# Order of the first blocks and weights, and the number of output row buffers, in an attention kernel with a gate

## The chip, the cores and the metric

The kernel runs on all 8 cores of one Trainium2 chip. Each core runs the same program on its own rows. The metric is the time of the slowest core, in microseconds (us) on the device.

## What is computed

From an input x of 8192 rows by 2048, the reference computes a layer norm, attention of 16 heads of 128 with a sliding window of 1024 and a soft cap, a gate from a binarised weight, and adds their product to x:

```
xn = layernorm(x)
q, k, v = xn @ Wq.T, xn @ Wk.T, xn @ Wv.T            # 16 heads of 128
s = 30 * tanh((q @ k.T / sqrt(128)) / 30)            # key j for query i: 0 <= i - j < 1024
attn = softmax(s) @ v @ Wo.T
bw = where(W >= 0, 1, -1) * mean(|W|, axis=1)
y = x + attn * silu(xn @ bw.T + bias)
```

## The kernel before

Core c owns 1024 rows and also reads the 1024 rows ahead of them, which the window needs as keys. `xs` holds these 2048 rows: rows 0 to 1023 are those ahead, rows 1024 to 2047 its own. They are handled as 16 blocks of 128 rows.

Pair 0. SyncE loads block t into one of six buffers (`xbuf`, L151), the seventh block once the first is normalised, and so on. VectorE takes mean and variance (L513 to L518). ScalarE makes 1/sqrt of the variance with Ln and Exp (`rstd`, L439, L441). POOL makes the second factor (L202) and the normalised block in bf16 (`xn_tm`, L207, a ring of four). TensorE transposes it in 16 pieces (`x_transpose`, L290), and ScalarE evicts it in two halves into `xn_fm` (`x_evict`, L446). Between the transposes TensorE computes the 20 tiles of pair 0 (a pair is two heads): T = 0 to 15 are, for each group of four blocks, two V tiles (L308, two blocks each) and two K tiles (L298, four blocks each), and T = 16 to 19 are the four Q tiles (L317), which read own rows only. A transpose stands behind each of the tiles 0 to 11. The results go through two PSUM banks (`pr_ps`), evicted by ScalarE.

Weights are loaded by POOL (`load`, L198), 2 MB of f32 in memory each, cast to 1 MB of bf16 in a ring of five (`wring`). An issue of POOL stands between its other instructions: Wv behind block 0, Wk behind block 2, Wq behind block 8. A ring place is free again when the tiles that read it are done (`proj_mm`).

Four constants are loaded by ScalarE's queue (L432 to L435): the identity for the transposes, the masks, a matrix for means, and a column of ones or zeros. TensorE and VectorE wait for all four before anything else (`const_ld`).

The middle. For pairs 1 to 7 each of the 20 tiles is followed by a slice of the attention of the pair before. The gate stage then has 4 x 9 tiles (L406, L414), beside the attention of pair 7.

The output stage has 32 tiles (L427, 16 matmuls of 128x512). For tile n VectorE multiplies by the gate (`om`, L646), waits for the load of its 128x512 block of x (`xr`), adds it (`out_st`, L651), and SyncE stores it (L191). There are four `xr` and four `out_st` buffers. SyncE issues the load for tile n once tile n - 4 is added (L185), in turn with the stores:

Of the kernel before, what the change touches and what calls it, by code (L numbers as in the profile page):

```python
# [24 lines left out]
NW = 5  # L25
VP = 130

SEMS = (
    "const_ld", "x_st", "x_mv", "x_rstd", "x_nmr", "xn_done", "xtr_mm", "xev",
    "ones_set", "proj_mm", "ev_act", "ev_dve", "s_mm", "tanh_done", "exp_done", "mask_done",  # L30
    "pv_mm", "rc_done", "norm_done", "o_tr", "abs_row", "abs_sum", "diag_set", "sgn_done", "bias_half", "u_done",
    "th_done", "z_done", "out_done", "x_log",
)
SEM_RINGS = {"x_ld": NXB, "w_ld": NW, "bias_ld": 4, "nat_ld": 1, "xr_ld": 4, "y_st": 4}


def build_nc():
# [31 lines left out]
    nat = nc.alloc_sbuf_tensor("nat", [128, 1024], F32)  # L69
    asum = nc.alloc_sbuf_tensor("asum", [128, 2, 16], F32)  # L70
# [15 lines left out]
    xr = nc.alloc_sbuf_tensor_at("xr", [128, 4, 512], F32, offset=at(k_fm[1]))  # L86
# [22 lines left out]
    def T_out(n):  # L109
        return 196 + n  # L110

# [34 lines left out]

    def prog_sync(e):
        for t in range(16):
            if t >= NXB:
                e.wait_ge(S["xn_done"], t - NXB + 1)  # L150
            e.dma_start(out=xbuf[t % NXB][:], in_=xs[t * 128:(t + 1) * 128, :]).then_inc(R["x_ld"][t % NXB], 16)  # L151
# [28 lines left out]
        for n in range(32 + 2):  # L180
            if n < 32:
                ob, tc = n // 8, n % 8
                if n >= 4:
                    e.wait_ge(S["out_done"], n - 3)
                e.dma_start(out=xr[:, n % 4], in_=xs[1024 + tc * 128:1024 + tc * 128 + 128,  # L185
                                                    ob * 512:ob * 512 + 512]).then_inc(R["xr_ld"][n % 4], 16)
            if n >= 2:
                m = n - 2
                ob, tc = m // 8, m % 8
                e.wait_ge(S["out_done"], m + 1)  # L190
                e.dma_start(out=y[tc * 128:tc * 128 + 128, ob * 512:ob * 512 + 512],  # L191
                            in_=out_st[:, m % 4]).then_inc(R["y_st"][m % 4], 16)
# [3 lines left out]
    def prog_gpsimd(e):  # L196
        def load(n, src):
            e.dma_start(out=w_tile(n), in_=src.rearrange("p a b -> p (a b)")).then_inc(R["w_ld"][n % NW], 16)  # L198

        for t in range(16):  # L200
            e.wait_ge(S["x_rstd"], t + 1)
# [3 lines left out]
            if t >= NXT:  # L205
                e.wait_ge(S["xtr_mm"], t - NXT + 1)
# [69 lines left out]
    def prog_tensor(e):  # L276
        e.wait_ge(S["const_ld"], 16 * 4)
# [7 lines left out]
        def x_transpose(t):  # L285
            e.wait_ge(S["xn_done"], t + 1)
            if t >= 2:
                e.wait_ge(S["xev"], 2 * (t - 1))
            for dk in range(16):
                m = e.transpose(tp(t)[:, dk * 128:dk * 128 + 128],  # L290
                                xn_tm[:, t % NXT, dk * 128:dk * 128 + 128], ident[:])
            m.then_inc(S["xtr_mm"], 1)
# [73 lines left out]
        for t in range(4):  # L366
            x_transpose(t)
        for T in range(20):
            nb, i = T // 4, T % 4
# [4 lines left out]
            if T == 16:  # L374
                e.wait_ge(R["w_ld"][w_q(0) % NW], w_val(w_q(0)))
            if T < 16 and i < 2:
                e.wait_ge(S["xev"], 8 * nb + 4 * i + 4)
                v_tile(0, T, 2 * nb + i)
            elif T < 16:
                k_tile(0, T, i - 2, nb)  # L380
            else:
                q_tile(0, T, (T - 16) % 2, (T - 16) // 2)
            if T < 12:
                x_transpose(4 + T)
        for g in range(1, NG):
            for t in range(20):
# [13 lines left out]
                attention(g - 1, t)  # L400
        for ob in range(4):
# [29 lines left out]
    def prog_scalar(e):  # L431
        e.dma_start(out=ident[:], in_=identh).then_inc(S["const_ld"], 16)  # L432
        e.dma_start(out=tri[:], in_=trih).then_inc(S["const_ld"], 16)
        e.dma_start(out=meanm[:], in_=meanh).then_inc(S["const_ld"], 16)
        e.dma_start(out=vcol_sb[:], in_=vcol).then_inc(S["const_ld"], 16)  # L435

        def rstd(t):
            e.wait_ge(S["x_mv"], t + 1)
            e.activation(mv[:, t, 2:3], mv[:, t, 5:6], AF.Ln).then_inc(S["x_log"], 1)  # L439
            e.wait_ge(S["x_log"], t + 1)  # L440
            e.activation(mv[:, t, 3:4], mv[:, t, 2:3], AF.Exp, scale=-0.5).then_inc(S["x_rstd"], 1)  # L441

        def x_evict(t):
            e.wait_ge(S["xtr_mm"], t + 1)
            for half in range(2):
                e.copy(xn_fm[:, 8 * half:8 * half + 8, t * 128:t * 128 + 128],  # L446
# [17 lines left out]
        rstd(0)  # L464
        for t in range(4):
            rstd(t + 1)
            x_evict(t)
        for T in range(20):
            e.wait_ge(S["proj_mm"], T + 1)
            nb, i = T // 4, T % 4  # L470
            if T < 16 and i < 2:
                j = 2 * nb + i
                e.copy(v_aug[0][:, 2 * j:2 * j + 2, :, 0:128],
                       pr_ps[:, T % 2].rearrange("p (c h d) -> p c h d", c=2, h=2)).then_inc(S["ev_act"], 1)
            elif T < 16:
                e.copy(k_fm[0][:, i - 2, nb * 512:nb * 512 + 512], pr_ps[:, T % 2]).then_inc(S["ev_act"], 1)
            else:
                oc, qb = (T - 16) % 2, (T - 16) // 2
                e.copy(q_fm[0][:, oc, qb * 512:qb * 512 + 512], pr_ps[:, T % 2]).then_inc(S["ev_act"], 1)
            if T < 12:  # L480
                if T + 5 < 16:
                    rstd(T + 5)
                x_evict(4 + T)
# [21 lines left out]
    def prog_vector(e):  # L505
        e.wait_ge(S["const_ld"], 16 * 4)
# [204 lines left out]
```

## Time and profile before

| what | us |
|---|---|
| median of 3 runs (lowest to highest) | 985.83 (983.09 to 988.07) |
| the profiled execution | 984.67 |
| span of its slowest core, core 1 | 983.1 |
| spans of the 8 cores | 972.3 to 983.1 |
| TensorE busy, core 1 | 931.2 (95%) |
| ScalarE, VectorE, POOL busy, core 1 | 361.7, 351.0, 108.4 |

The page is of core 1. The share of the chain that ended last is 90% TensorE and 7% DMA. TensorE is busy in all of the 40 slices of the span but the first and, in part, the second and two near the end. A stretch is read by the engine that the chain runs through there; the idle time of the others costs nothing.

### The profile page before, as it was taken

Reading aid. Unit: us, or ns where it says so; the run is one execution under the profiler, and the core shown is the slowest. Engines: PE = TensorE matmul, PEld = TensorE weight load, DVE = VectorE, ACT = ScalarE, POOL = GpSimd, SP = SyncE. Lnnn points to the kernel's source line nnn. Section 1 sums busy time; section 2 is a strip of 40 time slices with the busy share of each in tenths; the row PEclk is TensorE's granted clock in tenths of the full one; section 3 lists DMA queues with packets and bytes.
Section 4 is the critical chain, followed back from the end, with each engine's and each line's share of the span. In section 5 each row is a group of like instructions: output and inputs, shape, how many; then the busy total and the mean of one; then the engine's idle time right before and its main releaser. Section 6 shows DMA issues by size and latency. Waiting matters only on the chain.

```text
span 983.1 us, 16333 instructions; the slowest of 8 cores (972.3 to 983.1 us)
## 1 busy us (share of the span) xinstructions
PE 931.2 (95%) x6432; PEld 573.9 (58%) x6432; DVE 351.0 (36%) x749; ACT 361.7 (37%) x406; POOL 108.4 (11%) x112
## 2 busy tenths in 40 slices
PE   0499999999999999999999999999999999998998
PEld 0376546855865785586578558657845554443443
DVE  1772013333233333323233232323336565332443
ACT  0456244424443442444444344444436641100000
POOL 0545100000000000000000000000003335410000
PEclk9999999999999999999999999999999999999899
DMA  8797454161434317033431614342140433489763
GB/s 262 165 296 173 77 102 86 28 116 46 97 71 92 70 34 134 28 92 70 92 71 41 127 29 91 70 92 49 36 100 7 92 53 77 86 176 198 173 199 121
DMA packets 40523, 98.74 MB, mean 100 GB/s; under 512 B 20224, under 2 KB 20480, under 8 KB 33280
## 3 DMA queue, kind: packets, MB, share of 16 engines
q0 software_dynamic: 5760, 41.95, 24.3%
q1 hardware_dynamic: 34112, 55.59, 19.8%
q8 instruction: 52, 0.85, 0.3%
q10 hardware_dynamic: 576, 0.17, 0.1%
q14 instruction: 23, 0.19, 0.1%
HBM read 127.05 MB, written 8.39 MB: 138 GB/s over the span
## 4 chain that ended last, share of the span: by engine, by line
PE 90%; DMA 7%; DVE 1%; issue 1%; ACT 1%; POOL 0%; ACTq 0%; SPq 0%; DVEq 0%; POOLq 0%
PE pr_ps L308 23%; PE pr_ps L298 22%; PE pr_ps L317 11%; PE pr_ps L414 11%; PE pr_ps L427 8%; PE o_ps L352 7%; PE s_ps L337 5%; DMA xr<-xs 3%; DMA vcol_sb<-vcol 2%; DMA wring<-wv 2%; PE s_ps L290 1%; PE s_ps L340 1%; DVE om L646 0%; PE pr_ps L406 0%; DVE stats L513 0%
## 5 line engine op out<-in xcount | busy, mean ns | idle before, releaser
L455 ACT ACTIVATE s_ps<-s_ps 128x1024 f32<-128x1024 f32 x144 | 145.3, 1009 | 344.5 <-PE s_ps L337 205.4
L308 PE MATMUL pr_ps<-wring,xn_fm 128*128 128x256 bf16 x2048 | 236.5, 274 | 4.9 <-DMA wring<-wv 4.9
L298 PE MATMUL pr_ps<-xn_fm,wring 128*128 128x512 bf16 x1024 | 231.3, 379 | 0.0
L308 PEld LDWEIGHTS pr_ps<-wring,xn_fm 128*128 128x128 bf16 x2048 | 200.8, 98 | 35.8 <-issue 5.2
L298 PEld LDWEIGHTS pr_ps<-xn_fm,wring 128*128 128x128 bf16 x1024 | 99.1, 98 | 111.4
L461 ACT ACTIVATE ebuf<-s_ps 128x1024 bf16<-128x1024 f32 x144 | 147.5, 1024 | 21.2 <-ACT s_ps L455 0.9
L427 PE MATMUL pr_ps<-wring,o_fm 128*128 128x512 bf16 x512 | 112.7, 383 | 6.3 <-DVE om L646 6.3
L317 PE MATMUL pr_ps<-xn_fm,wring 128*128 128x512 bf16 x512 | 114.1, 379 | 0.0
L414 PE MATMUL pr_ps<-wring,xn_fm 128*128 128x512 bf16 x512 | 113.6, 379 | 0.1
L582 DVE CAST k_fm<-pr_ps 128x512 bf16<-128x512 f32 x56 | 38.7, 691 | 175.5 <-PE pr_ps L298 175.5
L585 DVE CAST v_aug<-pr_ps 128x512 bf16<-128x512 f32 x56 | 38.7, 691 | 145.3 <-PE pr_ps L308 145.3
L427 PEld LDWEIGHTS pr_ps<-wring,o_fm 128*128 128x128 bf16 x512 | 50.4, 99 | 68.4 <-issue 9.4
L317 PEld LDWEIGHTS pr_ps<-xn_fm,wring 128*128 128x128 bf16 x512 | 49.9, 98 | 58.7
L414 PEld LDWEIGHTS pr_ps<-wring,xn_fm 128*128 128x128 bf16 x512 | 49.8, 98 | 58.0 <-issue 0.3
L337 PE MATMUL s_ps<-q_fm,k_fm 128*128 128x512 bf16 (+3 forms) x288 | 80.7, 343 | 0.0
L352 PEld LDWEIGHTS o_ps<-v_aug,ebuf 128*128 128x128 bf16 x1152 | 67.9, 97 | 7.6 <-issue 1.3
L352 PE MATMUL o_ps<-v_aug,ebuf 128*128 128x129 bf16 x1152 | 70.6, 219 | 0.7 <-DVE ebuf L555 0.7
L290 PE MATMUL s_ps<-ident,xn_tm 128*128 128x128 bf16 x256 | 20.1, 242 | 33.2 <-POOL xn_tm L207 29.7
L513 DVE BATCH_NORM_STATS2 stats<-xbuf 128x6 f32<-128x512 f32 x64 | 39.5, 680 | 18.9 <-DMA xbuf<-xs 18.8
L589 DVE CAST q_fm<-pr_ps 128x512 bf16<-128x512 f32 x28 | 19.4, 691 | 67.1 <-PE pr_ps L317 67.1
L251 POOL TENSOR_TENSOR ubuf<-ubuf,bias_sb 128x512 f32<-128x512 f32 x24 | 36.0, 1498 | 56.8 <-DVE ubuf L632 54.9
L632 DVE TENSOR_TENSOR ubuf<-pr_ps,alpha_b 128x512 f32<-128x512 f32 x32 | 22.1, 690 | 51.9 <-PE pr_ps L414 51.7
(45 smaller groups left out, 439.7 us busy)
## 6 DMA issues: line engine op xcount, KB each, us to landing
xbuf<-xs SPq DMA_DIRECT2D x16, 1024.0 KB, 13.9
nat<-wfr SPq DMA_DIRECT2D x32, 512.0 KB, 5.8
wring<-wv POOLq DMA_DIRECT2D x8, 1024.0 KB, 9.3
wring<-wk POOLq DMA_DIRECT2D x8, 1024.0 KB, 9.1
wring<-wq POOLq DMA_DIRECT2D x8, 1024.0 KB, 9.9
wring<-wf POOLq DMA_DIRECT2D x8, 1024.0 KB, 8.9
wring<-wo POOLq DMA_DIRECT2D x8, 1024.0 KB, 14.2
xr<-xs SPq DMA_DIRECT2D x32, 256.0 KB, 5.5
```

Of the source, the lines that this page charges most:

```text
L298: m = e.matmul(pr_ps[:, T % 2], w[:, dk, oc * 128:oc * 128 + 128], xn_fm[:, dk, nb * 512:nb * 512 + 512], start=(dk == 0), stop=(dk == 15))
L308: m = e.matmul(pr_ps[:, T % 2, c * 256:c * 256 + 256], xn_fm[:, dk, rows:rows + 128], w[:, dk], start=(dk == 0), stop=(dk == 15))
L317: m = e.matmul(pr_ps[:, T % 2], w[:, dk, oc * 128:oc * 128 + 128], xn_fm[:, dk, 1024 + nb * 512:1024 + nb * 512 + 512], start=(dk == 0), s ...
L337: m = e.matmul(bank[:, 0:cut], k_fm[p][:, h, (kc + s) * 128:(kc + s + 1) * 128], q_fm[p][:, h, q0:q0 + cut], start=True, stop=True)
L352: m = e.matmul(o_ps[:, j, 0:129], ebuf[:, 9 * qB + slot_of(c), j * 128:j * 128 + 128], v_aug[p][:, 4 * qB + c, h, 0:129], start=(c == j), ...
L414: m = e.matmul(pr_ps[:, T % 2], xn_fm[:, dk, 1024 + tc * 128:1024 + tc * 128 + 128], w_half(w_f(ob, dk // 8))[:, dk % 8], start=(dk == 0), ...
L427: m = e.matmul(pr_ps[:, T % 2], o_fm[:, dk, tc * 128:tc * 128 + 128], w_half(w_o(ob, dk // 8))[:, dk % 8], start=(dk == 0), stop=(dk == 15))
L455: e.activation(s_ps[:, b:b + 2], s_ps[:, b:b + 2], AF.Tanh, scale=float(SCALE / CAP)).then_inc(S["tanh_done"], 1)
L461: e.activation(ebuf[:, 2 * k:2 * k + 2], s_ps[:, b:b + 2], AF.Exp, scale=float(CAP)).then_inc(S["exp_done"], 1)
L513: m = e.bn_stats(stats[:, t % 2, 6 * c:6 * c + 6], xbuf[t % NXB][:, 512 * c:512 * c + 512])
L582: m = e.tensor_copy(k_fm[p][:, oc, nb * 512:nb * 512 + 512], pr_ps[:, T % 2])
L585: m = e.tensor_copy(v_aug[p][:, 2 * j:2 * j + 2, :, 0:128], pr_ps[:, T % 2].rearrange("p (c h d) -> p c h d", c=2, h=2))
```

## The change

- The blocks of x come in another order: own rows first (`x_row`: block t is rows 1024 + 128 t, modulo 2048). `xn_fm` keeps its layout.
- Tiles of pair 0: 0 to 7 are V and K of the own rows, 8 to 11 are the four Q tiles, 12 to 19 are V and K of the rows ahead (`block0`). Two blocks are transposed before tile 0 and two behind it, then one behind each of the tiles 1 to 12 (`follow0`); before, four stood ahead of tile 0.
- POOL issues Wv and Wk ahead of all blocks, Wq behind block 3 instead of 8, Wk and Wv of pair 1 behind blocks 12 and 14 instead of 13 and 15. Wq of pair 1 and Wk of pair 2 wait for tile 20 instead of 16.
- The factor 1/sqrt is made on POOL by one power instruction with an exponent of -0.5. ScalarE's Ln and Exp go.
- Only the identity is loaded ahead and waited for by TensorE. The other three constants are issued by ScalarE behind the eviction of block 8, and VectorE writes the ones columns behind the last block's statistics.
- A transpose raises its semaphore twice, after 8 and after 16 pieces, so that ScalarE may evict the first half earlier.
- `xr` has twelve buffers, eight of them in the place of the attention's exponentials. SyncE issues twelve loads ahead, then load n + 12 behind store n.

```diff
-SEM_RINGS = {"x_ld": NXB, "w_ld": NW, "bias_ld": 4, "nat_ld": 1, "xr_ld": 4, "y_st": 4}
+SEM_RINGS = {"x_ld": NXB, "w_ld": NW, "bias_ld": 4, "nat_ld": 1, "xr_ld": NXR, "y_st": 4}
-    xr = nc.alloc_sbuf_tensor_at("xr", [128, 4, 512], F32, offset=at(k_fm[1]))
+    xr = [nc.alloc_sbuf_tensor_at(f"xr{i}", [128, 512], F32,
+                                  offset=at(k_fm[1]) + 2048 * i if i < 4 else at(ebuf) + 2048 * (i - 4))
+          for i in range(NXR)]
+    def block0(T):
+        if 8 <= T < 12:
+            return None, T - 8
+        return ((T if T < 8 else T - 4) // 4), T % 4
+    def follow0(T):
+        if T == 0:
+            return (2, 3)
+        return (T + 3,) if T <= 12 else ()
+    def x_row(t):
+        return (t * 128 + 1024) % SLAB
@@ prog_sync
-            e.dma_start(out=xbuf[t % NXB][:], in_=xs[t * 128:(t + 1) * 128, :]).then_inc(R["x_ld"][t % NXB], 16)
+            e.dma_start(out=xbuf[t % NXB][:], in_=xs[x_row(t):x_row(t) + 128, :]).then_inc(R["x_ld"][t % NXB], 16)
...
+        for n in range(NXR):
+            xr_load(n)
+        for n in range(32):
+            ob, tc = n // 8, n % 8
+            e.wait_ge(S["out_done"], n + 1)
+            e.dma_start(out=y[tc * 128:tc * 128 + 128, ob * 512:ob * 512 + 512],
+                        in_=out_st[:, n % 4]).then_inc(R["y_st"][n % 4], 16)
+            if n + NXR < 32:
+                xr_load(n + NXR)
@@ prog_gpsimd
+        e.memset(mhalf[:], -0.5).then_inc(S["half_set"], 1)
+        load(w_v(0), wv[0])
+        load(w_k(0), wk[0])
+        e.wait_ge(S["half_set"], 1)
         for t in range(16):
+            e.wait_ge(S["x_mv"], t + 1)
+            e.tensor_tensor(mv[:, t, 3:4], mv[:, t, 5:6], mhalf[:], ALU.pow).then_inc(S["x_rstd"], 1)
             e.wait_ge(S["x_rstd"], t + 1)
...
-            if t == 0:
-                load(w_v(0), wv[0])
-            if t == 2:
-                load(w_k(0), wk[0])
-            if t == 8:
+            if t == 3:
                 load(w_q(0), wq[0])
-            if t == 13:
+            if t == 12:
                 load(w_k(1), wk[1])
-            if t == 15:
+            if t == 14:
                 load(w_v(1), wv[1])
-        e.wait_ge(S["proj_mm"], 16)
+        e.wait_ge(S["proj_mm"], 20)
         load(w_q(1), wq[1])
         load(w_k(2), wk[2])
-        e.wait_ge(S["proj_mm"], 20)
@@ prog_tensor
-        e.wait_ge(S["const_ld"], 16 * 4)
+        e.wait_ge(S["ident_ld"], 16)
...
-        for t in range(4):
+        for t in range(2):
             x_transpose(t)
         for T in range(20):
...
+            a, i = block0(T)
+            if a is None:
+                q_tile(0, T, i % 2, i // 2)
+            elif i < 2:
+                e.wait_ge(S["xev"], 8 * a + 4 * i + 4)
+                v_tile(0, T, 2 * ((a + 2) % 4) + i)
             else:
-                q_tile(0, T, (T - 16) % 2, (T - 16) // 2)
-            if T < 12:
-                x_transpose(4 + T)
+                k_tile(0, T, i - 2, (a + 2) % 4)
+            for t in follow0(T):
+                x_transpose(t)
@@ prog_scalar
-            e.activation(mv[:, t, 2:3], mv[:, t, 5:6], AF.Ln).then_inc(S["x_log"], 1)
-            e.wait_ge(S["x_log"], t + 1)
-            e.activation(mv[:, t, 3:4], mv[:, t, 2:3], AF.Exp, scale=-0.5).then_inc(S["x_rstd"], 1)
```

TensorE at the start of pair 0, before: in the rows L290 is a transpose of a block (16 matmuls), L308 a V tile, L298 a K tile.

```order
L290 MATMUL s_ps<-ident,xn_tm 128x128 x64
L308 MATMUL pr_ps<-wring,xn_fm 128x256 x32
L290 MATMUL s_ps<-ident,xn_tm 128x128 x16
L308 MATMUL pr_ps<-wring,xn_fm 128x256 x32
L290 MATMUL s_ps<-ident,xn_tm 128x128 x16
L298 MATMUL pr_ps<-xn_fm,wring 128x512 x16
```

TensorE at the same place, changed: L314 is the transpose, L332 the V tile, L322 the K tile.

```order
L314 MATMUL s_ps<-ident,xn_tm 128x128 x32
L332 MATMUL pr_ps<-wring,xn_fm 128x256 x32
L314 MATMUL s_ps<-ident,xn_tm 128x128 x32
L332 MATMUL pr_ps<-wring,xn_fm 128x256 x32
L314 MATMUL s_ps<-ident,xn_tm 128x128 x16
L322 MATMUL pr_ps<-xn_fm,wring 128x512 x16
```

Two of the four transposes that stood ahead of the first V tile now stand behind it.

POOL at its start, before: L202 is the small factor, L207 the normalised block, L198 the issue of a weight load.

```order
L202 TENSOR_SCALAR mv<-mv 128x1
L207 TENSOR_SCALAR xn_tm<-xbuf_43,mv 128x2048
L198 DMA wring<-wv 128x4096
L202 TENSOR_SCALAR mv<-mv 128x1
L207 TENSOR_SCALAR xn_tm<-xbuf_44,mv 128x2048
```

POOL at its start, changed: L228 is the power instruction, L230 and L235 are the two others, L220 the issues.

```order
L222 MEMSET mhalf 128x1
L220 DMA wring<-wv 128x4096
L220 DMA wring<-wk 128x4096
L228 TENSOR_TENSOR mv<-mv,mhalf 128x1
L230 TENSOR_SCALAR mv<-mv 128x1
L235 TENSOR_SCALAR xn_tm<-xbuf_43,mv 128x2048
```

Both weight loads now stand ahead of the first block, and each block has one instruction more.

SyncE in the output stage, before: L185 loads output rows, L191 stores a tile, waiting for its add.

```order
L185 DMA xr_54<-xs 128x512 x3
L191 DMA y<-out_st_55 128x512 [waits out_done]
L185 DMA xr_54<-xs 128x512
L191 DMA y<-out_st_55 128x512 [waits out_done]
L185 DMA xr_54<-xs 128x512 [waits out_done]
```

SyncE at the same place, changed: L203 loads, L211 stores; `xr0` to `xr11` are the buffers.

```order
L203 DMA xr8_62<-xs 128x512
L203 DMA xr9_63<-xs 128x512
L203 DMA xr10_64<-xs 128x512
L203 DMA xr11_65<-xs 128x512
L211 DMA y<-out_st_66 128x512 [waits out_done]
L203 DMA xr0_54<-xs 128x512
L211 DMA y<-out_st_66 128x512 [waits out_done]
L203 DMA xr1_55<-xs 128x512
```

Before the first store there were three loads, now there are twelve, and the load behind store n is that of tile n + 12 instead of n + 3.

## Rows read from the trace of the kernel before

**Rows 1.** Cores: span of each, mean granted TensorE clock.

```profile
core 1: 983.1 us, clock 0.996
...
core 3: 981.7 us, clock 0.997
```

**Rows 2.** Timeline, core 1, 0 to 110: start, busy us, instructions [idle before].

```profile
20.48 0.28 DVE L508 COPY v_aug<-vcol_sb 128x16 bf16<-128x16 bf16 x2 [20.48 <-DMA vcol_sb<-vcol]
...
23.82 1.28 ACT L439 ACT_TABLE_LOAD   x1 [23.82 <-DVE mv L518]
25.12 0.20 ACT L439 ACTIVATE mv<-mv 128x1 f32<-128x1 f32 x1
...
25.81 0.26 POOL L202 TENSOR_SCALAR mv<-mv 128x1 f32<-128x1 f32 x1 [25.11 <-ACT mv L441]
26.24 2.05 POOL L207 TENSOR_SCALAR xn_tm<-xbuf,mv 128x2048 bf16<-128x2048 f32 x1 [0.18 <-POOL mv L202]
...
30.39 1.93 ACT L446 COPY xn_fm<-s_ps 128x1024 bf16<-128x1024 bf16 x2 [3.01 <-PE s_ps L290]
...
51.95 0.59 ACT L473 CAST v_aug<-pr_ps 128x512 bf16<-128x512 f32 x1 [9.26 <-PE pr_ps L308]
...
85.63 2.47 DVE L513 BATCH_NORM_STATS2 stats<-xbuf 128x6 f32<-128x512 f32 x4 [1.26 <-DMA xbuf<-xs]
```

**Rows 3.** Chain of waits that ended last: start, us, what.

```profile
2.47 17.92 DMA vcol_sb<-vcol
28.23 17.12 DMA wring<-wv
45.60 6.26 PE pr_ps L308 x32
...
57.13 3.45 PE pr_ps L298 x16
```

**Rows 4.** DMA issues of blocks 0 and 3, at 1.06 and 2.45: us to landing.

```profile
xbuf<-xs SPq DMA_DIRECT2D x1, 1024.0 KB, 7.8
...
xbuf<-xs SPq DMA_DIRECT2D x1, 1024.0 KB, 17.8
```

**Rows 5.** Timeline, TensorE: three rows of core 1, then two of core 3.

```profile
52.59 3.66 PE L308 MATMUL pr_ps<-wring,xn_fm 128*128 128x256 bf16 x32
...
128.49 3.62 PE L298 MATMUL pr_ps<-xn_fm,wring 128*128 128x512 bf16 x16
...
859.51 10.74 PE L427 MATMUL pr_ps<-wring,o_fm 128*128 128x512 bf16 x49
...
128.88 3.62 PE L298 MATMUL pr_ps<-xn_fm,wring 128*128 128x512 bf16 x16
...
861.58 2.75 PE L427 MATMUL pr_ps<-wring,o_fm 128*128 128x512 bf16 x12
```

**Rows 6.** Windows of 2 us: busy by engine, granted clock, DMA share, GB/s.

```profile
18.00:20.00 2.00, 0.00 (x0) 0.00 (x0) 0.00 (x0) 0.00 (x0) 0.00 (x0) 1.00 1.00 357
...
26.00:28.00 2.00, 0.00 (x0) 0.00 (x0) 1.79 (x6) 0.41 (x2) 1.82 (x2) 1.00 0.00 0
...
36.00:38.00 2.00, 1.48 (x14) 1.22 (x12) 2.00 (x4) 0.42 (x1) 1.75 (x2) 1.00 0.95 172
```

**Rows 7.** Page, DMA queues: packets, MB, share of 16 engines.

```profile
q0 software_dynamic: 5760, 41.95, 24.3%
```

**Rows 8.** Chain of waits, from 860 us on.

```profile
865.70 13.99 DMA xr<-xs
...
890.60 18.76 DMA xr<-xs
911.03 67.50 PE pr_ps L427 x304
```

**Rows 9.** DMA issue of the store at 893.62.

```profile
y<-out_st SPq DMA_DIRECT2D x1, 256.0 KB, 16.2
```

**Rows 10.** Windows of 3 us, after the second stall.

```profile
910.00:913.00 3.00, 1.97 (x5) 0.74 (x6) 2.79 (x5) 0.00 (x0) 0.00 (x0) 0.50 0.58 203
```

More of the change, by code:

```diff
@@ L288, in x_transpose @@
                 e.wait_ge(S["xev"], 2 * (t - 1))
[L289 to L292, printed above, removed]
+            for half in range(2):
+                for dk in range(8 * half, 8 * half + 8):
+                    m = e.transpose(tp(t)[:, dk * 128:dk * 128 + 128],
+                                    xn_tm[:, t % NXT, dk * 128:dk * 128 + 128], ident[:])
+                m.then_inc(S["xtr_mm"], 1)
         def k_tile(g, T, oc, nb):
@@ L462, in group @@
                 S["exp_done"], 1)
-        rstd(0)
-        for t in range(4):
-            rstd(t + 1)
+        for t in range(2):
             x_evict(t)
@@ L469, in prog_scalar @@
             e.wait_ge(S["proj_mm"], T + 1)
-            nb, i = T // 4, T % 4
-            if T < 16 and i < 2:
-                j = 2 * nb + i
+            a, i = block0(T)
+            if a is None:
+                oc, qb = i % 2, i // 2
+                e.copy(q_fm[0][:, oc, qb * 512:qb * 512 + 512], pr_ps[:, T % 2]).then_inc(S["ev_act"], 1)
+            elif i < 2:
+                j = 2 * ((a + 2) % 4) + i
                 e.copy(v_aug[0][:, 2 * j:2 * j + 2, :, 0:128],
                        pr_ps[:, T % 2].rearrange("p (c h d) -> p c h d", c=2, h=2)).then_inc(S["ev_act"], 1)
-            elif T < 16:
+            else:
+                nb = (a + 2) % 4
                 e.copy(k_fm[0][:, i - 2, nb * 512:nb * 512 + 512], pr_ps[:, T % 2]).then_inc(S["ev_act"], 1)
[L477 to L483, printed above, removed]
+            for t in follow0(T):
+                x_evict(t)
+                if t == 8:
+                    e.dma_start(out=tri[:], in_=trih).then_inc(S["const_ld"], 16)
+                    e.dma_start(out=meanm[:], in_=meanh).then_inc(S["const_ld"], 16)
+                    e.dma_start(out=vcol_sb[:], in_=vcol).then_inc(S["const_ld"], 16)
         for g in range(NG - 1):
@@ L505, in prog_vector @@
     def prog_vector(e):
-        e.wait_ge(S["const_ld"], 16 * 4)
-        for h in range(2):
-            m = e.tensor_copy(v_aug[0][:, :, h, 128:129], vcol_sb[:])
-        m.then_inc(S["ones_set"], 1)
         for t in range(16):
@@ L518, in prog_vector @@
             e.tensor_scalar(mv[:, t, 5:6], mv[:, t, 1:2], EPS, None, ALU.add).then_inc(S["x_mv"], 1)
+        e.wait_ge(S["const_ld"], 16 * 3)
+        for h in range(2):
+            e.tensor_copy(v_aug[0][:, :, h, 128:129], vcol_sb[:])
         e.wait_ge(S["xn_done"], 16)
@@ L650, in prog_vector @@
             e.wait_ge(S["ev_dve"], T - 19)
-            e.tensor_tensor(out_st[:, n % 4], om[:, n % 2], xr[:, n % 4], ALU.add).then_inc(S["out_done"], 1)
+            e.tensor_tensor(out_st[:, n % 4], om[:, n % 2], xr[n % NXR][:], ALU.add).then_inc(S["out_done"], 1)
     with contextlib.ExitStack() as stack:
```

47 lines of the change are left out of this document (15 added, 32 removed).

## The prediction

> **What bounds the kernel now.** I read the cores first, then the chain of waits, then the timeline of each place where that chain leaves TensorE. The slowest core ends at 983.1 us and the next at 981.7, both at a granted clock above 0.99 [rows 1], so this is not a clock problem. The profiled execution took 984.67 us, 1.57 more than the span of its slowest core, and the median of the runs shown is 985.83; I work in the profiled execution and add 1.16 at the end. The chain is TensorE all the way, with two exceptions, one at each end.
>
> At the start VectorE stands idle until the last of four small constants lands at 20.4 us [rows 2, 3], though the first block of x was there at 1.06 + 7.8 = 8.9 and the fourth at 2.45 + 17.8 = 20.3 [rows 4]. Then the load of Wv, queued on POOL behind the first normalisation, takes 17.1 us, and the first real tile starts at 45.60, at half speed (6.26 us, where a warm one takes 3.45) [rows 3]. At the end the chain leaves TensorE twice for a load of output rows, 14.0 and 18.8 us [rows 8].
>
> So I cut the span in three. Core 1: 128.49 us until pair 1 starts, 731.0 until the first output tile (859.51), 123.6 from there to the end. Core 3: 128.88, 732.7 and 981.7 - 861.58 = 120.1 [rows 1, 5]. The middle is TensorE without a gap and the change does not touch its order, so I carry it over whole.
>
> **The start, step by step.** Removed from the path: the wait for four constants (only the identity is waited for), the table load of 1.28 us, and Ln with Exp, which with their waits take from 25.12 to 25.81 [rows 2]. Added: one power instruction on POOL per block. The trace has none. The nearest row is POOL's multiply of the same 128x1 column, 0.26 us [rows 2]; with its wait I take 0.5, and keep 0.2 and 5 us as the ends, the upper end being some 20 times that row. In the before, block 0 goes from VectorE's start at 20.48 to the end of its eviction at 30.39 + 1.93 = 32.3, 11.8 us; without the table load and with 0.5 in place of 0.7 this is 10.3 us from landing to "evicted".
>
> Which block is now last? Tile 0 needs two blocks, tile 1 needs four, and both weights are issued ahead of them, at about 1 us. All 16 DMA engines work on both queues: their share stays near 1.00 whether x flows alone or beside a weight, but the bytes moved fall from 357 to 172 GB/s when a weight flows too [rows 6]. A weight's own price: the 40 weight loads took 24.3% of 983.1 us of all engines [rows 7], 5.97 us each. The bounds for block 3 are then 20.3 (the weights take nothing from x) and 20.3 + 12 = 32.3 (both weights, 12 us, are spent before block 3 is complete). With equal sharing from 3 us on, x has had 12 us of service by 27 us, and needs 18, so block 3 does come last; I take 32.3. A rule of the Trainium skill speaks for this end and so against putting both weights in front: "DMA: Bandwidth & Descriptors", Rules for kernel authors, says that spreading transfers over several issuing engines brings no bandwidth, since they run on the same DMA engines and interleave. The trace agrees as far as the two windows go. Were it otherwise, block 3 would stay at 20.3, tile 1 would start 12 us earlier, and the sum below would be 12 us lower.
>
> Tile 1 starts at 32.3 + 10.3 = 42.6. From tile 1 to pair 1 the before needs 128.49 - 52.59 = 75.9 us [rows 5], and the same 19 tiles and 12 transposes stand there now, in another order. One wait is new: tile 5 follows directly on the transpose of block 7, whose eviction it needs; on ScalarE that comes behind the eviction of tile 4 (0.59) and takes 1.93 [rows 2], less 0.9 of transpose: 1.9 us. Total 42.6 + 75.9 + 1.9 = 120.4, against 128.49: **8.1 us gained**.
>
> Does a later block take over? The DMA engines must deliver the same 16 blocks and three weights. Block 15 landed at 85.6 [rows 2] after some 6 us in which the DMA engines moved nothing [rows 6], between the sixth block and Wv; without them it lands near 80, is ready near 90, and seven tiles of 3.45 follow its transpose: 115. Block 7 has 24 + 2 x 3.6 = 31 us of x before it and 12 to 18 of weights, lands at 45 to 49, is normalised near 56, and its transpose is due at 60. Neither is last. Wq, issued behind block 3's normalisation near 40, has until tile 8 near 75. Moving Q into the middle costs nothing: it is cover for blocks 8 to 11. Wk of pair 1 now waits for the thirteenth normalisation, near 80, and is needed at 120, so 19 us of loading are hidden; Wq of pair 1 waits for tile 20 instead of 16 and has 60 us. The three small constants go behind block 8's eviction; first needed by the masks after pair 0.
>
> **The end.** 32 output tiles of 3.455 us are 110.6 us, and 983.1 - (911.03 + 67.50) = 4.6 us follow the last matmul: 115.1. The before has 123.6 on core 1 and 120.1 on core 3; the rest is stall plus the clock, which after the second stall is granted at 0.50, the lower of its two levels [rows 10]. With twelve buffers the load for tile n is issued after tile n - 12 and not n - 4, 8 x 3.45 = 27.6 us earlier, more than the longest landing of 18.8. Who is late next? The stores, of which four are in flight. One issued at 893.6 beside a weight load took 16.2 us [rows 9], and four tiles are 13.8 minus about 0.8 for the add and the issue: VectorE waits some 3.2 us. TensorE has two banks, so it stops only once VectorE's multiply of a tile starts more than 2.7 us late (3.45 less a multiply of about 0.7), and VectorE, with some 1.5 us of work in 3.45, makes up 2 us of the 3.2 by the next tile. I put 0.5 us: 115.6. Gain: **8.0 on core 1, 4.5 on core 3**. The twelve early loads are 3 MB, about 10 us of DMA under the second half of the gate stage, ahead of weights that have 25 us to spare.
>
> **The sum.** Core 1: 983.1 - 8.1 - 8.0 = 967.0. Core 3: 981.7 - 8.1 - 4.5 = 969.1, now the slowest. Plus 1.57 is 970.7 against 984.67, 14.0 less; on the median 985.83 - 14.0 = 971.8, say **972 us**.
>
> **Rivals.**
> A, x keeps its pace and the weights take what is left. For it: the blocks have a head start of some 2 us. Then block 5 is in at 24 and Wv at 30; tile 0 starts at 30 and takes 6.3, the next two transposes 2, tile 1 starts near 39, and no block is ever late: 39 + 75.9 = 115, 5.5 us better: 966.
> B, the clock falls again and again. TensorE now starts early and waits between blocks 1, 3 and 7. For it: after the second stall of the output stage the granted clock was 0.50 [rows 10], and the first tile at 45.60 cost 2.8 us extra. "TensorE: Matmul & The Clock Gate", HAM oscillation, describes this pattern of short work and DMA waits, where every burst begins slow. One gap costs 2.8, three cost 8.4: 975 to 980, so 977. Against it: from 42.6 on TensorE has work in a row.
> C, stores take the place of the row loads at the end. If two of them land 3 us later than the 16.2 us, because no stall thins the traffic any more, TensorE stops and restarts at the lower clock, 5 us in all as before: 977.
> D, the power instruction is slow, and this is the side above the before. POOL has 16 in a row, each block 3.0 us without it. The start ends at about 15 + 15 periods + 25.3 (transpose of block 15 and seven tiles). Even with the 4.5 us gained at the end of core 3, the kernel is slower once that passes 133.4, a period of 6.2, so a power instruction over 3.2 us. At 5 us the period is 8: 160 for the start, and 1013 in all. Against it: 0.26 us for the other one-column operation.
> E, the change does not do what it says at the start: block order is right but DMA is the bound throughout, and the start ends where block 15 lets it. By the numbers above that is 115, below the forecast, so it cannot bind unless the rate falls by over 6%; then 973 to 976.
>
> **How the numbers follow.** Forecast 0.58 (968 to 975), A 0.14, B 0.11, C 0.08, E 0.05, D 0.04. The range goes from 962, A with its best end, to 980, B and C at their worst. Half a per cent, 4.9 us, is about what a measurement of this kernel tells from no change. Below 980.9: forecast, A, C, E and most of B, 0.93. Within: the tail of B and C and a power instruction near 3 us, 0.04. Above: D, 0.03.
>
> **What would show it.** Right: VectorE starts near 9 us; block 3 is evicted at 40 to 43; pair 1 starts near 120; no wait of VectorE for output rows; TensorE works from the first output tile to the last in 111 us with waits for stores under 4 us each on VectorE alone. Wrong: a POOL power row above 1 us; block 3 landing before 25 (then A); tiles of 6 us after the first (then B); TensorE idle in the output stage with VectorE waiting for a store (then C); the middle stretch other than 731 to 733 us.

## The result, and the profile after

The changed kernel takes 978.36 us (median of seven runs) against 985.79 for the kernel before on the same chip: a ratio of 0.9923 (95% interval 0.9902 to 0.9943). The forecast was 972, the range 962 to 980. The direction and the range hold; of the 14 us foreseen, 7.4 came. Two of the seven executions, in which some cores showed a lower granted clock, are left out of the ratio, and the last four experiments below, where cores 4 to 7 showed it in every kernel, have no ratio and are read on cores 0 to 3.

The cores of the profiled execution, which took 977.38 us:

```profile
core 0: 975.8 us, clock 0.991
core 1: 975.6 us, clock 0.994
...
core 4: 967.7 us, clock 0.995
```

Core 3, forecast to be slowest at 969.1, ends at 971.5; now core 0 is. As in the prediction I cut every core in three. Pair 1 starts at its first score matmul less the 3.46 us of tile 20:

| core 0 of the changed kernel | forecast | measured |
|---|---|---|
| pair 1 starts | 120.4 | 126.21 - 3.46 = 122.75 |
| middle | 731.0 or 732.7 | 732.7 |
| output stage | 115.6 | 975.8 - 855.45 = 120.3 |

Over the eight cores the start is 120.7 to 122.8 (before: 121.8 to 124.2 on four and 128.5 to 129.5 on the other four, among them cores 1 and 3 of [rows 5]), the middle 731.0 to 732.9 (before: 731.0 to 732.7) and the output stage 115.9 to 120.3 (before: 117.3 to 123.6). The start of core 0, in the timeline (start, busy us, instructions [idle before, and what ended it]):

```profile
8.04 2.47 DVE L530 BATCH_NORM_STATS2 stats<-xbuf 128x6 f32<-128x512 f32 x4 [8.04 <-DMA xbuf<-xs]
...
11.30 0.57 POOL L228 TENSOR_TENSOR mv<-mv,mhalf 128x1 f32<-128x1 f32 x1 [8.49 <-DVE mv L535]
...
15.78 1.28 ACT L465 ACT_TABLE_LOAD   x1 [15.78 <-PE s_ps L314]
...
31.31 2.47 DVE L530 BATCH_NORM_STATS2 stats<-xbuf 128x6 f32<-128x512 f32 x4 [1.12 <-DMA xbuf<-xs]
...
38.02 1.86 PE L314 MATMUL s_ps<-ident,xn_tm 128*128 128x128 bf16 x16 [3.17 <-POOL xn_tm L235]
...
41.20 6.57 PE L332 MATMUL pr_ps<-wring,xn_fm 128*128 128x256 bf16 x32 [1.31 <-ACT xn_fm L465]
...
63.61 3.65 PE L332 MATMUL pr_ps<-wring,xn_fm 128*128 128x256 bf16 x32 [1.87 <-ACT xn_fm L465]
...
126.21 0.22 PE L361 MATMUL s_ps<-q_fm,k_fm 128*128 128x128 bf16 x1
```

VectorE starts at 8.04 where it stood until 20.48 [rows 2]. The power instruction takes 0.57 us. Block 3 is in at 31.3, tile 1 starts at 41.20, tile 5 waits 1.87 us. What was not in the sum is the 6.57 us of tile 1 (5.12 to 6.57 on the eight cores), where a warm tile, one at the higher clock, takes 3.65. The windows around it (busy time of PE, PEld, DVE, ACT, POOL, then granted clock, DMA share, GB/s):

```profile
8.00:28.00 20.00, 4.22 (x35) 3.65 (x36) 6.68 (x14) 5.14 (x5) 5.73 (x6) 1.00 1.00 216
...
36.00:40.00 4.00, 1.86 (x16) 1.63 (x16) 3.50 (x8) 1.30 (x2) 3.56 (x5) 0.62 0.97 322
40.00:44.00 4.00, 2.80 (x14) 1.98 (x15) 3.42 (x9) 1.05 (x2) 3.59 (x4) 0.50 1.07 301
...
908.00:911.00 3.00, 3.00 (x9) 1.07 (x8) 0.41 (x1) 0.00 (x0) 0.00 (x0) 0.54 0.96 302
```

TensorE stood idle for half of 36 to 40, and the granted clock went to 0.50, the lower of its two levels, just as tile 1 came. The first window answers to [rows 6]: with both weights and x under way the DMA engines move 216 GB/s at a share of 1.00, against 357 for x alone. Both weights took long to land (DMA issues at 1.6 and 2.3 us: us to landing):

```profile
wring<-wv POOLq DMA_DIRECT2D x1, 1024.0 KB, 17.7
...
wring<-wk POOLq DMA_DIRECT2D x1, 1024.0 KB, 26.2
```

The last window above belongs to the output stage. Its chain of waits answers to [rows 8]:

```profile
861.25 14.60 DMA y<-out_st
...
876.78 12.26 DMA y<-out_st
...
889.97 20.46 DMA y<-out_st
```

And the waits from 840 us on (who waits <- for whom: us in all, times, longest):

```profile
DVE out_st L671 <- DMA y<-out_st: 22.3, 9, 7.1
...
PE pr_ps L455 <- DVE om L666: 2.8, 2, 2.6
```

The loads of output rows have left the chain; three stores stand there instead. VectorE waits for stores nine times, once so long (7.1 us) that both PSUM banks are full, TensorE stops for 2.6 us, and the clock falls (0.54 in 908 to 911), so that the tile behind the stop takes 5.30 us:

```profile
906.57 5.30 PE L455 MATMUL pr_ps<-wring,o_fm 128*128 128x512 bf16 x16 [2.61 <-DVE om L666]
```

This is rival C's mechanism.

### The profile page after: what moved, and what is told of

Read it like the earlier page. It is cut to its first block, busy times and chain, and to the rows that moved or that the text cites. A ratio compares the mean times of both kernels' runs of the same rounds, so it can differ in the third digit from the quotient of the medians.

```text
span 975.8 us, 16183 instructions; the slowest of 8 cores (967.7 to 975.8 us)
## 1 busy us (share of the span) xinstructions
PE 928.0 (95%) x6325; PEld 574.4 (59%) x6432; DVE 351.6 (36%) x749; ACT 354.6 (36%) x373; POOL 117.7 (12%) x129
## 4 chain that ended last, share of the span: by engine, by line
PE 88%; DMA 8%; issue 1%; DVE 1%; ACT 1%; POOL 0%; SPq 0%; DVEq 0%; ACTq 0%; POOLq 0%
PE pr_ps L332 23%; PE pr_ps L322 22%; PE pr_ps L341 11%; PE pr_ps L442 11%; PE o_ps L376 7%; PE pr_ps L455 6%; PE s_ps L361 5%; DMA y<-out_st 5%; DMA xbuf<-xs 3%; PE s_ps L314 1%; PE s_ps L364 1%; PE pr_ps L434 0%; ACT xn_fm L465 0%; DVE out_st L671 0%; DVE stats L530 0%
## 5 line engine op out<-in xcount | busy, mean ns | idle before, releaser
L332 PE MATMUL pr_ps<-wring,xn_fm 128*128 128x256 bf16 x2048 | 238.0, 275 | 4.5 <-ACT xn_fm L465 4.5
L322 PE MATMUL pr_ps<-xn_fm,wring 128*128 128x512 bf16 x992 | 227.5, 379 | 1.7
L332 PEld LDWEIGHTS pr_ps<-wring,xn_fm 128*128 128x128 bf16 x2048 | 201.5, 99 | 36.9 <-issue 5.1
L322 PEld LDWEIGHTS pr_ps<-xn_fm,wring 128*128 128x128 bf16 x1024 | 99.2, 98 | 111.6
L341 PE MATMUL pr_ps<-xn_fm,wring 128*128 128x512 bf16 x496 | 113.4, 379 | 0.8
L361 PE MATMUL s_ps<-q_fm,k_fm 128*128 128x512 bf16 (+3 forms) x254 | 73.2, 340 | 1.4
L314 PE MATMUL s_ps<-ident,xn_tm 128*128 128x128 bf16 x256 | 19.3, 236 | 27.0 <-POOL xn_tm L235 27.0
```

The costliest lines, as they stand in the source:

```text
L322: m = e.matmul(pr_ps[:, T % 2], w[:, dk, oc * 128:oc * 128 + 128], xn_fm[:, dk, nb * 512:nb * 512 + 512], start=(dk == 0), stop=(dk == 15))
L332: m = e.matmul(pr_ps[:, T % 2, c * 256:c * 256 + 256], xn_fm[:, dk, rows:rows + 128], w[:, dk], start=(dk == 0), stop=(dk == 15))
L341: m = e.matmul(pr_ps[:, T % 2], w[:, dk, oc * 128:oc * 128 + 128], xn_fm[:, dk, 1024 + nb * 512:1024 + nb * 512 + 512], start=(dk == 0), s ...
L361: m = e.matmul(bank[:, 0:cut], k_fm[p][:, h, (kc + s) * 128:(kc + s + 1) * 128], q_fm[p][:, h, q0:q0 + cut], start=True, stop=True)
```

## The experiments

The two halves of the change first; then each suspected cost; then what the start is worth in other forms. The interval of a ratio is 95%, and a ratio is always against the kernel before on the same chip. The kernels ran on more than one chip, so the ratios can be compared and the times in us only roughly. The stage columns give the lowest and the highest core of the profiled execution.

| kernel | us | ratio (interval) | pair 1 starts | output stage |
|---|---|---|---|---|
| changed kernel | 978.36 | 0.9923 (0.9902 to 0.9943) | 120.7 to 122.8 | 115.9 to 120.3 |
| rows only | 977.80 | 0.9957 (0.9944 to 0.9971) | 120.9 to 128.5 | 114.8 to 115.9 |
| start only | 980.11 | 0.9966 (0.9950 to 0.9982) | 120.5 to 121.7 | 116.9 to 125.3 |
| identity only | 974.03 | 0.9921 (0.9900 to 0.9944) | 114.2 to 117.0 | 116.9 to 124.0 |
| eight stores | 971.46 | 0.9886 (0.9869 to 0.9903) | 119.6 to 122.8 | 114.8 to 115.2 |
| late weights | 975.73 | 0.9913 (0.9891 to 0.9935) | 119.2 to 123.2 | 115.0 to 122.5 |
| Wk behind block 1 | 976.60 | 0.9926 (0.9900 to 0.9952) | 118.8 to 122.0 | 115.5 to 126.2 |
| warm | 975.57 | 0.9907 (0.9888 to 0.9926) | 119.0 to 120.7 | 114.9 to 120.2 |
| identity, rows, eight stores | 966.44 | 0.9816 (0.9799 to 0.9832) | 115.0 to 118.7 | 114.8 to 115.5 |

The last four experiments are not in the table; their stages are those of cores 0 to 3.

**Rows only.** The kernel before with the twelve row buffers and the new order of SyncE in the output stage.

```diff
+NXR = 12
...
-        for n in range(32 + 2):
+        for n in range(NXR):
+            xr_load(n)
+        for n in range(32):
```

> The kernel before with twelve row buffers and nothing else. My theory after the result: at the end the stores have taken the place of the row loads as VectorE's wait, so this part alone gives only some of what I forecast. It expects the start as before (pair 1 from 122 to 129.5 us on the cores), the output stage at 116 to 120.5 us in place of 117.3 to 123.6, VectorE waiting for stores 9 to 22 us and for rows not at all, and a total 2 to 4 us below the kernel before. Rival: the end gives all of the 7.5 us and the start nothing for the slowest core; then this run is 6 to 8 us faster. Second rival: stores are as late as the rows were, 0 to 1 us.

Measured: output stage 114.8 to 115.9 over the cores, below the 116 to 120.5 expected. VectorE waits for stores 2.3 to 10.8 us in all and never for rows; the longest, core 7:

```profile
DVE out_st L655 <- DMA y<-out_st: 10.8, 5, 5.5
```

So the row loads were the stall, and taking it away is worth in this stage what the forecast said (core 1: 123.6 to 115.9, core 3: 120.1 to 115.7). The same buffers lose up to 4.4 us more in the changed kernel. The forecast of this term came out for the old start and missed with the new one.

**Start only.** The changed kernel with four row buffers and the old order of SyncE.

```diff
-NXR = 12
-        for n in range(NXR):
-            xr_load(n)
-        for n in range(32):
+        for n in range(32 + 2):
```

> The changed kernel with the four row buffers of before, so the start alone. The theory expects pair 1 at 120.5 to 123 us on all cores, the output stage as before at 117 to 124 us with VectorE waiting for rows, and a total 3 to 6 us below the kernel before. The rival that the whole gain comes from the end expects 0 to 1 us.

Measured: the start is that of the changed kernel, the output stage that of the kernel before, with these waits on core 2:

```profile
DVE out_st L667 <- DMA xr<-xs: 17.7, 4, 8.2
...
PE pr_ps L451 <- DVE om L662: 6.7, 2, 3.6
```

The parts add up: 0.34% and 0.43% make 0.77%, the whole of the change. Each is known to some 0.15%, so that the halves disturb each other by 1 or 2 us is not excluded, but neither undoes the other.

**Identity only.** The kernel before, with one edit: only the identity is loaded ahead and waited for; the other three constants go behind the eviction of block 8 and VectorE's ones columns behind the last statistics. The rows' order, Wv behind block 0, Wk behind block 2, Ln and Exp stay.

```diff
-        e.wait_ge(S["const_ld"], 16 * 4)
+        e.wait_ge(S["ident_ld"], 16)
```

> The kernel before, changed in one thing: only the identity is waited for at the start, the three other constants are loaded later. Block order, weight order, Ln and Exp on ScalarE and four row buffers stay. Theory that the two weights in front of the own rows cost the changed kernel block 3 (31 us in place of 20): here the rows come first, Wv is issued near 16 and Wk near 23, tile 0 starts near 32 and tile 1 near 39, tile 2 waits for Wk until about 44, and pair 1 starts at 114 to 118, earlier than the 121 to 123 of the changed kernel; total 8 to 13 us below the kernel before. Rival, that own rows first and weights in front are what gained the time: pair 1 not before 123, total within 4 us of before.

Measured: pair 1 starts at 114.2 to 117.0, on the mean 6.5 us earlier than in the changed kernel, and this edit alone is worth as much as the whole change (0.9921 against 0.9923). Its timeline on core 6 shows why:

```profile
7.27 2.47 DVE L511 BATCH_NORM_STATS2 stats<-xbuf 128x6 f32<-128x512 f32 x4 [7.27 <-DMA xbuf<-xs]
...
17.35 2.47 DVE L511 BATCH_NORM_STATS2 stats<-xbuf 128x6 f32<-128x512 f32 x4
...
25.44 1.86 PE L290 MATMUL s_ps<-ident,xn_tm 128*128 128x128 bf16 x16 [1.32 <-ACT xn_fm L444]
...
30.65 4.98 PE L308 MATMUL pr_ps<-wring,xn_fm 128*128 128x256 bf16 x32 [3.35 <-DMA wring<-wv]
...
36.36 3.66 PE L308 MATMUL pr_ps<-wring,xn_fm 128*128 128x256 bf16 x32
```

Block 3 is in the statistics at 17.35 (31.31 on core 0 of the changed kernel), all four transposes are done before Wv is in, and tile 1 follows tile 0 after 5.7 us, warm. Tile 0 is 3 us later than the changed kernel's 27.51, tile 1 is 4.8 us earlier. The weights in front of the blocks bought tile 0 and paid with tile 1.

**Eight stores.** The changed kernel with eight buffers for the stores, four of them in the place of `k_fm[0]`.

```diff
-    out_st = nc.alloc_sbuf_tensor_at("out_st", [128, 4, 512], F32, offset=at(v_aug[1]))
+    out_st = [nc.alloc_sbuf_tensor_at(f"out_st{i}", [128, 512], F32,
+                                      offset=(at(v_aug[1]) if i < 4 else at(k_fm[0])) + 2048 * (i % 4))
+              for i in range(NST)]
```

> The changed kernel with eight store buffers in place of four. Theory that the store of tile n - 4 is what stops VectorE and then TensorE: VectorE waits for stores under 2 us in sum, the output stage is 115.0 to 116.0 us on every core in place of 115.9 to 120.3, total 3 to 4.5 us below the changed kernel. Rival, that weight loads or the banks are late themselves: the wait moves to TensorE before its weights or to the row loads, and the total gains under 1 us.

Measured: the ratio falls from 0.9923 to 0.9886, some 3.6 us; no wait of VectorE for a store, and an output stage of 114.8 to 115.2 on all cores, which is about the floor of 115.1 that the prediction worked out. The wait for stores was thus worth up to 5 us of the output stage, on core 0 all of the miss there.

**Late weights.** The changed kernel with Wv behind block 0 and Wk behind block 2, as before.

```diff
-        load(w_v(0), wv[0])
-        load(w_k(0), wk[0])
...
+            if t == 0:
+                load(w_v(0), wv[0])
+            if t == 2:
+                load(w_k(0), wk[0])
```

> The changed kernel with Wv issued behind block 0 and Wk behind block 2, as before the change; Wq stays behind block 3, all else stays. Theory that the two weights in front take 12 us of DMA from blocks 0 to 3: blocks 1 to 3 land by 12 to 21 us instead of 18 to 31, Wv near 31, tile 0 starts near 31, tile 1 near 38, pair 1 starts at 113 to 117, some 6 us earlier than in the changed kernel; total 4 to 7 us below it. Rival, that moving the weights in front gained time and the constants alone cost the rest: pair 1 starts later than 122.

Measured: no gain at the start, where 113 to 117 was expected. Its mean over the cores is 121.0; the changed kernel has 122.0 there, and two other kernels with that same start (start only, eight stores) 121.1 and 121.0. The blocks did come early, but the timeline of core 0 has a new link:

```profile
30.72 5.14 PE L334 MATMUL pr_ps<-wring,xn_fm 128*128 128x256 bf16 x32 [9.37 <-DMA wring<-wv]
35.70 1.95 PE L316 MATMUL s_ps<-ident,xn_tm 128*128 128x128 bf16 x32
40.35 5.32 PE L334 MATMUL pr_ps<-wring,xn_fm 128*128 128x256 bf16 x32 [2.70 <-ACT xn_fm L467]
```

Blocks 2 and 3 were in by about 22, but their transposes stand behind tile 0 (`follow0`), so their evictions come after it too: 9.6 us from tile to tile instead of 5.7. I had charged the whole difference to the weights' place; the place of two transposes holds tile 1 as well. Tile 1 also still takes 5.32 us on six of the eight cores.

**Wk behind block 1.** The changed kernel with only Wk moved back, behind block 1.

```diff
-        load(w_k(0), wk[0])
...
+            if t == 1:
+                load(w_k(0), wk[0])
```

> The changed kernel with Wk alone moved, from the front to behind block 1. Wv stays in front. Theory: block 1 lands as before the edit at 18 us, block 3 near 25 instead of 31, tile 1 starts near 35.5 instead of 41, tile 2 waits for Wk until 41 to 43; pair 1 at 115 to 118, between the changed kernel (121 to 123) and the run with both weights late. Rival, that Wv is what delays block 3: block 3 lands at 29 or later and pair 1 starts after 120.

Measured: block 3 is in at 25.7 on core 1 and tile 1 starts at 39.99; on core 0 it starts at 37.27 but takes 5.32 us. On both it waits 2.70 us for an eviction, as with late weights. The start is 120.1 on the mean, not the 115 to 118 expected: 1 to 2 us better, which the time does not resolve. The same link holds it.

**Warm.** The changed kernel with 80 filler matmuls of 128 columns between tile 0 and tile 1, into the PSUM bank that tile 1 will overwrite.

```diff
+                if t == 2:
+                    keep_warm(20)
                 x_transpose(t)
+                if t in (2, 3):
+                    keep_warm(40 if t == 2 else 20)
```

> The changed kernel with 80 small matmuls of the identity into the bank of tile 1 (20 behind tile 0, 40 behind the transpose of block 2, 20 behind that of block 3), whose result tile 1 overwrites. They do nothing but keep TensorE busy in the gaps. Theory that tile 1 takes 6.0 to 6.6 us only because the clock is at its lower level after the waits for blocks 2 and 3: tile 1 takes 3.7 us, granted clock 1.00 from 36 to 48 us, pair 1 starts 2 to 3 us earlier, at 119 to 120.5. Rival, that tile 1 would then wait elsewhere, for block 4 or Wk: tile 2 starts no earlier and pair 1 is unchanged within 0.5 us.

Measured: tile 1 takes the 3.65 us of a warm one on all eight cores, and the clock stays up, here on core 6:

```profile
42.11 3.65 PE L332 MATMUL pr_ps<-wring,xn_fm 128*128 128x256 bf16 x32 [0.60 <-ACT xn_fm L473]
```
```profile
40.00:44.00 4.00, 3.40 (x46) 3.06 (x43) 3.39 (x7) 1.93 (x2) 3.36 (x5) 1.00 0.98 291
```

Pair 1 starts at 119.8 on the mean, against 122.0 in the changed kernel and 121.0 to 121.1 in the others with its start; on core 0 it is 120.1 for 122.75. Nothing else was moved, and tile 1 starts no earlier for it (core 0: 41.48 for 41.20). So the lower clock of one gap costs 1.2 to 2.2 us of the start on the mean of the cores, and the forecast had nothing for it. "TensorE: Matmul & The Clock Gate", HAM oscillation, of the Trainium skill says that waits between short bursts make each burst begin slow; the trace agrees for this gap.

**Identity, rows, eight stores.** The kernel before with three edits only: identity alone waited for, twelve row buffers, eight store buffers.

> The kernel before with three edits: only the identity waited for at the start, twelve row buffers, eight store buffers. Block order, weight order and Ln with Exp as before. If start and end add up: pair 1 at 114 to 117.5, middle 731 to 732.7, output stage 114.8 to 115.3 on every core, slowest span near 964, total 17 to 19 us below the kernel before, and faster than the changed kernel by 10. Rival, that cores which reach the end together slow each other's transfers so much that eight store buffers are not enough: output stage 116 or more.

Measured: 966.44 us, ratio 0.9816 (0.9799 to 0.9832), the lowest ratio of all, about 1.1% below that of the changed kernel. The own rows first, the weights in front, the power instruction and the early first half of an eviction are not in it. Slowest span 966.2 us, the output stage 114.8 to 115.5.

**Late weights, four transposes ahead, eight stores; and the same with Wq behind block 6.** Both keep the own rows first, Q in the middle and the power instruction. The edit of Wq's place is in the second kernel alone.

```diff
-        if T == 0:
-            return (2, 3)
-        return (T + 3,) if T <= 12 else ()
+        return (T + 4,) if T < 12 else ()
...
-            if t == 3:
+            if t == 6:
                 load(w_q(0), wq[0])
```

> The changed kernel with Wv behind block 0 and Wk behind block 2 (as before the change), four blocks transposed ahead of tile 0 and block T + 4 behind tile T (as before the change), and eight store buffers. Own rows first, Q in the middle, Wq behind block 3, power on POOL stay. Theory that with the weights late the start is held by the two transposes and four half evictions between tile 0 and tile 1 (10.3 us from tile to tile in place of 5.7) and by the eviction wait before tile 5 (1.9): with both gone pair 1 starts 5 to 6 us earlier than in the run with late weights alone, at 114 to 117; total 965 to 968. Rival, that Wq so early takes that time from blocks 4 to 7: pair 1 starts at 118 or later.

> The same with Wq behind block 6 in place of block 3. If Wq beside blocks 4 to 7 costs nothing, pair 1 starts within 0.5 us of the run before it. If it takes 6 us of DMA time from them, TensorE's waits for blocks 5 to 8 shrink and pair 1 starts 2 to 4 us earlier, at 112 to 115, total 963 to 966. Rival, that own rows first brings nothing at all over the old order: the same 114.5 to 118 as the kernel before with the identity wait alone.

Measured on cores 0 to 3: pair 1 starts at 120.8 to 121.5 in the first, where I expected 114 to 117, and at 114.3 to 118.6 in the second. The first, core 1:

```profile
37.66 3.66 PE L335 MATMUL pr_ps<-wring,xn_fm 128*128 128x256 bf16 x32
...
42.16 2.47 DVE L533 BATCH_NORM_STATS2 stats<-xbuf 128x6 f32<-128x512 f32 x4 [6.40 <-DMA xbuf<-xs]
...
48.92 1.52 PE L317 MATMUL s_ps<-ident,xn_tm 128*128 128x128 bf16 x16 [3.26 <-POOL xn_tm L234]
50.24 4.86 PE L325 MATMUL pr_ps<-xn_fm,wring 128*128 128x512 bf16 x16
```

Tile 1 is warm and early now (37.66), but VectorE waits 6.40 us for block 6, as it did for block 5, and TensorE in turn waits for block 6 and runs a tile at 4.86 us. Wq, issued at 25.95 behind block 3's normalisation, flows beside blocks 5 and 6, whose transposes stand behind tiles 1 and 2, though nothing reads it before tile 8. Moving it three blocks back gives about 4 us (mean of four cores 121.0 against 116.6). And with that, the new order gives 114.3 to 118.6, where the old one gave 115.0 to 118.7, and 114.2 to 116.5 on the same four cores in the next experiment: own rows first, together with the power instruction and the half evictions, is worth nothing that these cores show. Wq's place alone was not changed in the changed kernel; there it can't bring tile 1 forward, as Wq is issued at 37.7, when block 3 is in.

**Identity and rows, four stores.** The kernel before with the identity alone waited for and twelve row buffers: the fastest kernel with four store buffers again.

> The kernel before with the identity wait and twelve row buffers, four store buffers. It separates two reasons why the output stage took 114.8 to 115.9 us with twelve row buffers on the old start, but 115.9 to 120.3 on the changed one. If what counts is that the two cores of a pair reach the stage together (within 1.7 us in the changed kernel, 3.4 to 7.3 us apart in the other), then here, where they are 1 to 4 us apart, VectorE waits for stores 8 to 20 us and the stage is 115.5 to 120. If it is something in the new start itself, the stage is 114.8 to 115.9 here too. Total 968 to 972.

Measured on cores 0 to 3: output stage 115.1 to 117.9, spans 963.3 to 964.4. Core 2:

```profile
DVE out_st L656 <- DMA y<-out_st: 12.7, 6, 6.8
```

Here too VectorE waits for stores, 8.5 to 13.4 us on the four cores and so more than with rows only, and the stage is up to 3 us longer than the shortest ones.

**No last weight loads.** The changed kernel without the three last loads of Wo; the last twelve output tiles are computed with the weights that lie in the ring by then.

```diff
-        e.wait_ge(S["proj_mm"], T_out(7) + 1)
-        load(w_o(2, 1), wo[2, :, 8:16])
-        load(w_o(3, 0), wo[3, :, 0:8])
-        e.wait_ge(S["proj_mm"], T_out(15) + 1)
-        load(w_o(3, 1), wo[3, :, 8:16])
...
-                    e.wait_ge(R["w_ld"][w_o(ob, half) % NW], w_val(w_o(ob, half)))
+                    if 2 * ob + half < 5:
+                        e.wait_ge(R["w_ld"][w_o(ob, half) % NW], w_val(w_o(ob, half)))
```

> The changed kernel without the last three weight loads and the waits for them, so the last twelve output tiles are computed with old weights and their output is wrong. Four store buffers. Theory that a store takes 9 to 20 us only while a weight load runs: from tile 8 on no store takes over 5 us, VectorE's waits for stores fall to those of the first eight tiles (under 8 us), the output stage is 114.8 to 115.5 us. Rival, that the row loads queued ahead of the stores are the reason: the waits stay near 9 to 22 us.

Measured on cores 0 to 3: output stage 114.9 to 115.0. The longest waits are those of core 0:

```profile
DVE out_st L667 <- DMA y<-out_st: 3.7, 2, 3.1
```

The waits fall from 22.3 to 3.7 us with four store buffers. The changed kernel itself did not run on this chip, but the kernel of the experiment before did, with its weight loads, and waited 8.5 to 13.4 us on the same cores. The row loads are still there, so what stretches the stores is the traffic of the weights beside them, not the number of row loads. More buffers or less traffic both remove the stall.

## Why the prediction was half right

**What bounds the two ends.** Right: both exceptions in the chain were real stalls. Either half alone gives time, and neither hides behind the other.

**The power instruction and the factor.** Right: 0.57 us against 0.5, far from the 3.2 from which rival D would make the kernel slower. The table load was not removed but moved: ScalarE now does it ahead of its first eviction, at 15.78, where block 1 comes later anyway.

**Block 3 and tile 1.** Right: 32.3 and 42.6 were forecast, 31.3 and 41.2 measured; the weights did delay block 3 by nearly their whole service, and rival A is out. But tile 1 then began at half clock. The step that failed is "Total 42.6 + 75.9 + 1.9 = 120.4": the rate of tile 1 was taken from [rows 5], where the kernel before had it right behind another tile. I had the price in rival B ("one gap costs 2.8"), and set against it that TensorE has work in a row from 42.6 on, which says nothing of the gap before it. From tile 1 to pair 1 core 0 took 81.55 us, not 77.8: 2.9 is tile 1 itself (6.57 for 3.65), as the warm kernel shows. The other 0.9 is a miscount, "the same 19 tiles and 12 transposes": before, the transpose of block 4 stands ahead of tile 1 and 11 follow it; in the changed kernel 12 follow it, and one lengthens the step from tile to tile by 0.9 us. The transpose of block 4, core 1 before and core 0 changed:

```profile
51.69 1.06 PE L290 MATMUL s_ps<-ident,xn_tm 128*128 128x128 bf16 x16
```
```profile
47.60 1.06 PE L314 MATMUL s_ps<-ident,xn_tm 128*128 128x128 bf16 x16
```

The first stands ahead of tile 1 (52.59 in [rows 5]), the second behind tile 1 (41.20). So the start came out 2.4 us late: 1.4 us early at tile 1, then 2.9 and 0.9 over.

**Tile 5, block 15, the middle, Q and the small constants.** Right: 1.87 for 1.9; the trace has no later wait of TensorE before pair 1; the middle is what it was.

**The output stage.** The loads of rows did leave. The second step that failed is the term of the stores, "I put 0.5 us: 115.6". I took [rows 9], 16.2 us, as the longest landing of a store; the longest now is 20.5, and one wait of 7.1 us is past the 2.7 us that the two banks cover. Core 0 pays 4.7 us, of which 2.8 are TensorE's waits and 1.7 the tile of 5.30 us; core 3 pays only 1.3. Rival C named this, with 5 us as its price, and got 0.08, since I read one landing of the old schedule and took it for the longest of the new one.

**The sum.** The forecast's terms for core 3 are 120.4 + 732.7 + 115.6 = 968.7. Core 0 is 975.8: 2.4 more at the start and 4.7 more at the end. B with one gap and C both came, on one core. I had priced each alone, as if one excluded the other.

**What the argument missed though the sum came close.** The 8.1 us at the start were laid to the change as a whole. By the runs, dropping the wait for the constants gives them and some 5 us more (core 1: 128.49 to 114.9), and the rest of the change at the start takes those 5 back: weights in front of the blocks, two transposes behind tile 0, Wq early, with the half clock as a result of the gap. Undoing the first or the first two leaves the start near 121; with all three undone it is 116.6. So the gain at the start was less than half of what could be had (mean of the cores: 126.0 before, 122.0 in the changed kernel, 115.5 with identity only), and that the forecast came near the measured start is no proof of the argument for weights in front. That the kernel before could have had tile 1 near 36 by one edit could have been estimated from its own rows: blocks landing 3.8 us apart (8.9 to 20.3 for blocks 0 to 3) [rows 4], Wv 17 us after block 0's normalisation [rows 3].

**Open.** Why four store buffers suffice with rows only (waits of 2 to 11 us) and not in the changed kernel (22.3 on core 0). One theory, mine when I ran identity and rows, is that neighbouring cores (0 and 1, 2 and 3, and so on) slow each other when they reach the output stage together: they are 3.4 to 7.3 us apart with rows only and within 1.7 us in the changed kernel, and with identity and rows, 0.9 and 2.5 us apart on the four cores read, the waits (8.5 to 13.4 us) and the stage (115.1 to 117.9) came out near what it expected. Against it: in late weights core 4 comes 5.6 us behind core 5 and still takes 119.8 us, and in warm core 6 comes 3.1 us behind core 7 and takes 120.2. No run moved one core against another, and so the cause is not shown. That the traffic of the weight loads is what the stores meet is shown; which of the loads, and of which core, is not.

## What to carry to other kernels

Moving a load to the front pays only for the first consumer; ask which transfer it pushes back, and whether the second consumer then meets a gap, which costs its length and a tile at half clock. Before reordering, take away the wait that is plainly idle (here that for tiny constants, issued beside megabytes) and measure that alone. When a stall of loads is removed, size the next ring, here that of the stores, by the longest landing in the busy stretch and a margin: here the longest landing went from the 16.2 us that I had read to 20.5.

## What the runs showed of the hardware

- A weight load that casts costs the DMA engines about as much as two blocks of x. It writes 1 MB and reads 2 MB, and took 5.97 us of all 16 engines (24.3% of 983.1 us over 40 loads, [rows 7]); a block of x of 1 MB at the 357 GB/s of [rows 6] is 2.9 us. So while weights and x flow together, 216 GB/s are moved against 357 at the same share of 1.00.
- Beside such loads a store of 256 KB landed in up to 20.5 us. Without the last three weight loads VectorE's waits for stores were 3.7 us at most, against 22.3.
- 80 small matmuls with no use kept the granted clock at 1.00 through a wait and made the start 1.2 to 2.2 us shorter on the mean of the cores.
- The granted clock of the windows before tile 0 reads 1.00, yet transposes there take 1.86 us for a warm 1.06, and tile 0 takes 4.92 to 5.96 us on the eight cores of the changed kernel. At the start of a kernel the duration of a tile tells its speed, not that column.
